# The sixth expert's combine weights spread by a DMA broadcast instead of a selector product

### What is the reference?

```python
logits = x @ gate_w.T
probs = softmax(logits)
rw, sel = top_k(probs, 2)
rw = rw / rw.sum(axis=-1, keepdims=True)
combine = zeros((T, 8)).at[arange(T)[:, None], sel].add(rw)
down = einsum('td,ebd->teb', x, wd) + bd[None]
h = gelu(down) * combine[:, :, None]
expert_out = einsum('teb,edb->td', h, wu) + combine @ bu
shared = gelu(x @ ws_d.T + bs_d) @ ws_u.T + bs_u
out = expert_out + shared
```

### What does the change do?

Unit 6 moves from the list of units whose weights are spread by a product to the list of those spread by a transfer. With it `comb_wide` gets a fourth plane of 512 columns, one more broadcast of 256 KB is issued behind the three others, the selector matrix loses one plane, and TensorE's `spread(6)` with its wait goes. `h_weighted(6)` waits for its transfer and reads `comb_wide` in SBUF instead of the PSUM bank.

```diff
-BY_TRANSFER = [3, 4, 5]
-BY_PRODUCT = [1, 2, 6, 7, 8]
+BY_TRANSFER = [3, 4, 5, 6]
+BY_PRODUCT = [1, 2, 7, 8]
...
             def spread(e):
                 if e in LAST_SPREAD:
                     pe.wait_ge(g_ready, LAST_SPREAD[e] + 1)
-                elif e == 6:
-                    pe.wait_ge(h_ready, 2)
                 elif e > 1:
                     pe.wait_ge(h_ready, e - 1)
                 else:
```

### Where does the old version spend its time?

How to read it: one execution, slowest core, us unless ns; L and a number is a source line. 1 busy time by engine, 2 the same in 40 slices (tenths; PEclk the granted TensorE clock), 3 DMA queues, 4 the chain that set the end, 5 groups by cost and what they waited for, 6 DMA issues and landing times.

```text
span 148.6 us, 3214 instructions; the slowest of 8 cores (147.5 to 148.6 us)
## 1 busy us (share of the span) xinstructions
PE 138.3 (93%) x1147; PEld 111.9 (75%) x1147; DVE 108.7 (73%) x334; ACT 88.8 (60%) x237; POOL 71.5 (48%) x82
## 2 busy tenths in 40 slices
PE   6988999989999989999998999999999999999950
PEld 4757888865888758876676689999988888787830
DVE  1786789998546886989899679529876445777782
ACT  3077478899667786698978353228594606573320
POOL 0273899999295563800491193500763023360220
PEclk9999999999999999999999999999999999999997
DMA  4999980940000000399400000230007100000034
GB/s 140 171 260 327 315 269 0 291 139 0 4 0 0 0 4 2 93 319 293 151 4 0 0 4 2 69 88 7 0 4 187 24 4 0 0 0 0 0 141 141
DMA packets 5487, 12.84 MB, mean 86 GB/s; under 512 B 1096, under 2 KB 2376, under 8 KB 5088
## 3 DMA queue, kind: packets, MB, share of 16 engines
q1 hardware_dynamic: 5328, 12.32, 28.5%
q0 software_dynamic: 144, 0.33, 0.9%
HBM read 11.58 MB, written 1.06 MB: 85 GB/s over the span
## 4 chain that ended last, share of the span: by engine, by line
PE 77%; DVE 9%; ACT 6%; DMA 3%; issue 2%; POOL 1%; DVEq 0%; SPq 0%; POOLq 0%; ACTq 0%
PE s_bank L652 12%; PE t_bank L680 11%; PE t_bank L652 6%; PE y_bank L544 5%; PE s_bank L506 5%; PE y_bank L680 4%; PE t_bank L515 4%; PE t_bank L453 3%; PE t_bank L459 3%; PE t_bank L456 3%; DMA x_all<-early 3%; PE t_bank L519 3%; ACT probs L806 3%; PE y_bank L554 2%; DVE s_bank L1228 2%; PE y_bank L563 2%
## 5 line engine op out<-in xcount | busy, mean ns | idle before, releaser
L806 ACT ACTIVATE probs<-s_bank,neg_max 128x208 f32<-128x208 f32 x64 | 27.3, 438 | 8.7 <-DVE neg_max L1228 8.1
L1228 DVE CUSTOM_DVE_ANT_0 s_bank<-s_bank,mask_sb 128x208 f32<-128x208 f32 x64 | 22.3, 402 | 8.4 <-PE s_bank L506 8.2
L1107 POOL TENSOR_TENSOR wu_lo<-wu_raw,wu_hi 128x512 fp32r<-128x512 f32 x8 | 10.7, 1348 | 23.9 <-ACT wu_hi L756 15.4
L806 ACT ACTIVATION_READ_ACCUMULATOR probs<-s_bank,neg_max 128x1 f32 x64 | 13.2, 207 | 0.0
L652 PE MATMUL s_bank<-x2T_hi,wd_hi 128*128 128x256 f32 (+1 forms) x36 | 11.9, 331 | 0.0
L652 PE MATMUL s_bank<-x2T_lo,wd_hi 128*128 128x256 f32 (+1 forms) x36 | 11.5, 319 | 0.0
L652 PE MATMUL s_bank<-x2T_hi,wd_lo 128*128 128x256 f32 (+1 forms) x36 | 11.4, 318 | 0.0
L1219 DVE COPY pT_rest<-t_bank 80x512 f32<-80x512 f32 x16 | 10.8, 673 | 0.7 <-PE t_bank L519 0.7
L506 PE MATMUL s_bank<-kT,qT 32*64 32x208 f32 x256 | 10.7, 359 | 0.3
L1444 DVE TENSOR_TENSOR h_lo<-h_sb,h_hi 128x512 fp32r<-128x512 f32 x8 | 6.0, 756 | 6.7 <-ACT h_hi L756 6.6
L680 PE MATMUL t_bank<-wu_hi,h_hi 128*128 128x512 f32 x27 | 10.7, 395 | 0.2 <-DVE h_lo L1444 0.2
(11 more groups left out here) (220 smaller groups left out, 401.8 us busy)
## 6 DMA issues: line engine op xcount, KB each, us to landing
wu_raw<-wu SPq DMA_DIRECT2D x1, 2304.0 KB, 13.0
w_raw<-early SPq DMA_DIRECT2D x6, 256.0 KB, 6.8
wd_raw<-wd SPq DMA_DIRECT2D x1, 1536.0 KB, 7.1
wo_raw_sb<-early SPq DMA_DIRECT2D x1, 1024.0 KB, 11.0
x_all<-early SPq DMA_DIRECT2D x3, 256.0 KB, 4.5
wd_raw<-wd SPq DMA_DIRECT2D x1, 768.0 KB, 4.5
comb_wide<-comb_rows_dram SPq DMA_DIRECT2D x3, 256.0 KB, 5.0
out_rows<-x_all SPq DMA_DIRECT2D x3, 256.0 KB, 2.1
```

Of the source, the lines that this page charges most:

```text
L806: nc.scalar.activation(probs[:, c % 2, g, :], s_bank[g][:, 0:WINDOW], ACT.Exp, bias=neg_max[:, c % 2, g:g + 1], scale=-1.0, accum_out=row_ ...
L1107: nc.gpsimd.tensor_tensor(wu_lo[:, e % BUFS, :], wu_raw[:, e, :], wu_hi[:, e % BUFS, :].bitcast(F32), ALU.subtract).then_inc(wu_lo_ready, 1)
L1228: nc.vector.tensor_tensor_reduce(out=s_bank[g][:, 0:WINDOW], in0=s_bank[g][:, 0:WINDOW], in1=mask_sb[:, c // REP, :], scale=-SCALE, scalar ...
```

### How fast was the old version?

| What | Before |
| --- | --- |
| median of 3 runs, us | 150.79 (150.64 to 151.22) |
| profiled execution, its own time, us | 150.37 |
| its span on the slowest core, us | 148.6 |
| spans of the eight cores, us | 147.5 to 148.6 |
| TensorE (PE) busy | 138.3 us, 93% |
| VectorE (DVE) busy | 108.7 us, 73% |
| ScalarE (ACT) busy | 88.8 us, 60% |
| GpSimd (POOL) busy | 71.5 us, 48% |
| share of TensorE in the chain that ended last | 77% |
| granted TensorE clock, cores | 0.990 to 0.997 |

### Did it help?

New time over old: 1.0031, so close to no change.

| What | Before | After |
| --- | --- | --- |
| median of 22 runs, us | 150.65 (150.22 to 151.44) | 151.30 (150.52 to 152.01) |
| ratio to the kernel before | | 1.0031, 95% interval 1.0015 to 1.0046 |
| span of the profiled execution, us | 148.6 | 149.6 |
| spans of the eight cores, us | 147.5 to 148.6 | 148.2 to 149.6 |
| TensorE busy, us | 138.3 | 137.7 |

The changed kernel is slower by 0.31%, about 0.47 us of 150.65, with 0.23 to 0.69 us as the interval; the two medians lie 0.65 us apart. Its granted clock is no lower, so the clock doesn't explain it.

A forecast was written before the change was run, and what follows sets the result against it. TensorE, busy almost without a break, was taken to wait for VectorE's last low part, ending at 136.66 us. That plus 0.5 us, with the transfer free and TensorE's 0.23 eaten by the wait, gave 151.3 us, range 150.8 to 151.9.

The forecast's parts named there:

- the last low part on VectorE: End of VectorE's chain, after which TensorE runs without a gap: to end near 137.2 us instead of 136.66.
- How long VectorE stands: Sixth expert's weighting on VectorE: free at 131.06 us, gets through behind GpSimd's first operation, at 132.77 instead of 132.09.
- the forecast's dearer case: Sixth weighting: VectorE doesn't get in between GpSimd's two operations, waits until 133.50, chain slips 1.3 us, time 152.1 us.
- The transfer: One more 256 KB broadcast, starting with the other three: lands long before 131 us and costs nothing.
- The removed product: One of three selector products before the fifth expert's up product: 0.23 us of TensorE, eaten by the wait.
- VectorE's last three instructions: After the sixth low part on VectorE: follow on at 0.65 us each, the eighth's weighting among them.
- The sixth's low part: On VectorE, after the sixth weighting: to end at 134.60 us instead of 134.04.
- Without any standing: If VectorE didn't wait for GpSimd at all: the removed product would give back 0.23 us, time 150.6 us.

### Why was the prediction right?

- The main cause. Moving the sixth expert's combine weights from PSUM to SBUF gave VectorE's weighting two SBUF operands while GpSimd worked on the low parts of the up weights, and the weighting took 1.80 us instead of 0.64: it stood until GpSimd's instruction was done. With the two GpSimd instructions of that stretch cut from 512 columns to 8, the same weighting took 0.70 us and the kernel 150.23 us, against 151.30 with them and 150.65 for the kernel before. The path from the start of the fifth expert's low part on VectorE to the eighth's first up product on TensorE, 6.41 us before, was 6.86 us in the changed kernel and 6.08 us with GpSimd cut short in it. The same cut in the kernel before shortened its path by only 0.08 us.
- The size. The prediction put the last low part on VectorE 0.5 us later and the time at 151.3 us, counted from a median of 150.79; the path grew by 0.43 to 0.46 us on the eight cores, the time by 0.31% (0.15% to 0.46%), to 151.30 us against 150.65.
- How long VectorE stands. It was read from a low part early in the mixture that ended 0.55 us behind a GpSimd instruction, that VectorE doesn't wait for all of GpSimd's queued work but goes in ahead of its next instruction. That held. GpSimd's first instruction took 1.30 us as before and its second 1.75 instead of 1.31, since the second now waited for VectorE. Had VectorE waited for both, it would have been the forecast's dearer case, put at 1.3 us. By this trace an instruction of 1.80 us for 0.69 us of work is one that stood about 1.1 us, and the profile counts the standing as busy time.
- The Trainium skill says the same in SBUF — State Buffer, section Who interferes with whom: a VectorE instruction with two SBUF inputs contends with a GpSimd instruction that reads SBUF, one with at most one SBUF input, outside the 2-port perf modes, doesn't, and whoever comes second is blocked, not slowed. The traces agree: 1.80 us with two SBUF operands beside GpSimd's 512 columns, 0.70 beside 8 columns, 0.64 with one operand in PSUM.
- The transfer. It was taken to be free, as it starts some 20 us before it is needed. With the transfer added to the kernel before and waited for, while the product was still made and read, the kernel took 150.71 us, ratio 1.0002 (0.9977 to 1.0026), and the path stayed at 6.40 us.
- The removed product. Its 0.23 us of TensorE was said to be eaten by a wait. With the product put back unread the changed kernel took 151.20 us and its path 6.86 us, against 151.30 and 6.86 us without it; TensorE's wait ahead of the sixth expert was 0.24 us shorter instead. The saving is real where nothing stands behind it: with GpSimd cut short in both kernels, the one without the product has the shorter path, 6.08 against 6.33 us.
- What was off. The prediction let VectorE's last three instructions follow on one another. In fact ScalarE's high part of the eighth expert, 0.64 us, lies on the path, and the low part of the eighth's up weights, which VectorE makes meanwhile, does not; the two take about the same time, so the sum came out nearly the same. The sixth's low part was put 0.56 us later and came 0.44 later, as GpSimd's second instruction was done sooner than forecast.
- Where luck helped. The prediction let a later VectorE move the end one for one, and nearly so it was. But the chain of the kernel before left TensorE for ScalarE's high part of the eighth's up weights, which ended at 135.25 us, and went to VectorE only from there; VectorE's weighting of the eighth expert ended at 135.25 too. The two stood level, so the whole delay passed through. The prediction didn't look at this.
- VectorE the other way. An earlier VectorE gains little, as the other path then decides. With GpSimd's work cut short in the kernel before, VectorE ended the sixth's and seventh's low parts 0.5 us earlier, the path only 0.08 us shorter, and the time no different that shows (150.62 us, ratio 1.0010, 0.9987 to 1.0034). Without any standing the forecast was 150.6 us, with 0.23 us given back; with GpSimd cut short in the changed kernel the path gave back 0.33 us: 0.25 between the kernels with and without the product, and 0.08 that the cut gives without the change.

Not tried: a GpSimd instruction moved in time instead of cut, so how much of the cost another order of the same work would save stays open. Nor was another size or type of the two instructions.

### What carries over to other kernels?

Before you move an operand from PSUM to SBUF to spare TensorE a product, look at what GpSimd does in that stretch: here an elementwise instruction of VectorE with both inputs in SBUF ended 0.55 us behind the GpSimd instruction that it met, and so took 1.80 us beside one of 1.30. The same 1.80 us was there three times in the kernel before, for the third to fifth experts; there the chain of waits ran through TensorE, and the time tells at the sixth, where VectorE stands level with TensorE's path. When an operation freed on the busiest engine brings nothing, compare the step between two of its instructions before and after: the time is there as a wait.

### What did the runs show of the hardware?

In a queue of two GpSimd instructions, a waiting VectorE instruction got in between them each time: on all eight cores the pair took 3.00 to 3.01 us in the changed kernel and 2.99 to 3.01 with the selector product put back unread, against 2.55 to 2.56 in the kernel before. GpSimd's second instruction grew by 0.44 us (1.31 to 1.75), the first not at all. The blocked VectorE instruction ended 0.55 us behind the end of the other, less than the 0.69 that it takes alone.
